# Recurrent stage of a two-layer Perceiver: weights by relu and exp of two differences, operands in PSUM, sums by TensorE

## What was changed

The two pairs of weights are now taken from two differences, `e = (w_exp + o) - k` and `d = (k + u) - o`: exp(-relu(-d)) and exp(-relu(d)) are the weights `Bc` and `A`, and likewise `A2` and `B2` from `e`. The maxima and the differences from them are gone, and GpSimd computes nothing in this stage. The keys and values are read where the projections left them in PSUM. Two sums, of the denominator and of the numerator, are made by TensorE, which multiplies both addends by the identity and accumulates in PSUM; the division reads the sums there. The projections' loops are exchanged, the receptance is mixed after the maxima, and the output products use four banks and wait for each channel half alone.

```diff
--- before.py
+++ after.py
@@ -377,17 +377,25 @@
 
             return score[m // 2 % 2][:, 512 * (m % 2):512 * (m % 2) + 512]
 
-        rw = {k: sem("rw_" + k) for k in "w tr trc y mx pj kv s pa ex o out res".split()}
+        rw = {k: sem("rw_" + k) for k in "w tr trc y mx pj sr s ex ad o out res".split()}
         rw_vec = at("rw_vec", 51200, [5, 2])
         rw_wexp = at("rw_wexp", 51216, [2])
         rw_rest = at("rw_rest", 51224, [3, 2])
         rw_nat = at("rw_nat", 40960, [4, 2, D])
         rw_W = at("rw_W", 23168, [4, 2, D])
         rw_y, rw_x = (at(f"rw_{k}", 3072 * n, [3, 2, B, S]) for n, k in enumerate("yx"))
-        rw_k, rw_v, rw_uk, rw_sr, rw_no, rw_A, rw_A2, rw_B2, rw_num, rw_den, rw_out = (
-            at(f"rw_{k}", 6144 + 1024 * n, [2, B, S]) for n, k in enumerate("k v uk sr no A A2 B2 num den out".split()))
+        rw_e, rw_d, rw_Bc, rw_sr, rw_bv, rw_A, rw_A2, rw_B2, rw_num, rw_den, rw_out = (
+            at(f"rw_{k}", 6144 + 1024 * n, [2, B, S]) for n, k in enumerate("e d Bc sr bv A A2 B2 num den out".split()))
         rw_o, rw_p, rw_q = (at(f"rw_{k}", 17408 + 1032 * n, [2, B, S + 1]) for n, k in enumerate("o p q".split()))
-        rw_Bc = rw_uk
+
+
+        def rw_product(n, m):
+
+            return (score[0][:, 512 * m:512 * m + 512], score[1][:, 512 * m:512 * m + 512], bank[2 + m][:])[n]
+
+        def by_batch(ap):
+
+            return ap.rearrange("p (b t) -> p b t", b=B)
 
 
         SL = 2 * TOK
@@ -736,13 +744,6 @@
                 pool.memset(rw_o[:, :, :, 0:1], NEG)
                 pool.memset(rw_p[:, :, :, 0:1], 0.0)
                 pool.memset(rw_q[:, :, :, 0:1], 0.0).then_inc(rw["s"], 1)
-                for m in range(2):
-                    pool.wait_ge(rw["s"], 3 * m + 3)
-                    pool.tensor_tensor(rw_A[:, m], rw_o[:, m, :, 0:S], rw_no[:, m], ALU.subtract).then_inc(rw["pa"], 1)
-                    pool.tensor_tensor(rw_Bc[:, m], rw_uk[:, m], rw_no[:, m], ALU.subtract).then_inc(rw["pa"], 1)
-                    pool.wait_ge(rw["ex"], 2 * m + 2)
-                    pool.wait_ge(rw["kv"], 5 + m)
-                    pool.tensor_tensor(rw_no[:, m], rw_Bc[:, m], rw_v[:, m], ALU.mult).then_inc(rw["pa"], 1)
 
             def chunk_mixture():
                 link(pool.iota(iota_s, pattern=[[1, SL]], base=0, channel_multiplier=0, allow_small_or_imprecise_dtypes=True))
@@ -1080,23 +1081,21 @@
                 for n in range(3):
                     for f in range(2):
                         act.activation(rw_y[:, n, f, :, 1:S], xt[:, f, :, 0:S - 1], ACT.Copy, scale=rw_rest[:, n, f:f + 1]).then_inc(rw["y"], 1)
+
+                def weights_of_maximum(m, count, diff, below, above):
+
+                    act.wait_ge(rw["s"], 3 * m + count)
+                    act.activation(below[:, m], diff[:, m], ACT.Relu, scale=-1.0)
+                    link(act.activation(above[:, m], diff[:, m], ACT.Relu))
+                    act.activation(below[:, m], below[:, m], ACT.Exp, scale=-1.0)
+                    act.activation(above[:, m], above[:, m], ACT.Exp, scale=-1.0).then_inc(rw["ex"], 1)
+
                 for m in range(2):
-                    act.wait_ge(rw["pj"], m + 1)
-                    act.activation(rw_k[:, m].rearrange("p b t -> p (b t)"), score[0][:, 512 * m:512 * m + 512], ACT.Copy).then_inc(rw["kv"], 1)
-                    act.activation(rw_uk[:, m].rearrange("p b t -> p (b t)"), score[0][:, 512 * m:512 * m + 512], ACT.Identity, bias=rw_vec[:, 1, m:m + 1]).then_inc(rw["kv"], 1)
-                for m in range(2):
-                    act.wait_ge(rw["pj"], m + 3)
-                    act.activation(rw_v[:, m].rearrange("p b t -> p (b t)"), score[1][:, 512 * m:512 * m + 512], ACT.Copy).then_inc(rw["kv"], 1)
-                for m in range(2):
-                    act.wait_ge(rw["s"], 3 * m + 4)
-                    act.activation(rw_A2[:, m], rw_A2[:, m], ACT.Exp)
-                    act.activation(rw_B2[:, m], rw_B2[:, m], ACT.Exp).then_inc(rw["ex"], 1)
-                    act.wait_ge(rw["pa"], 3 * m + 2)
-                    act.activation(rw_A[:, m], rw_A[:, m], ACT.Exp)
-                    act.activation(rw_Bc[:, m], rw_Bc[:, m], ACT.Exp).then_inc(rw["ex"], 1)
+                    weights_of_maximum(m, 3, rw_e, rw_A2, rw_B2)
+                    weights_of_maximum(m, 4, rw_d, rw_Bc, rw_A)
                 for m in range(2):
                     act.wait_ge(rw["pj"], m + 5)
-                    act.activation(rw_sr[:, m].rearrange("p b t -> p (b t)"), bank[2 + m][:], ACT.Sigmoid).then_inc(rw["kv"], 1)
+                    act.activation(rw_sr[:, m].rearrange("p b t -> p (b t)"), rw_product(2, m), ACT.Sigmoid).then_inc(rw["sr"], 1)
 
             def chunk_mixture():
                 act.wait_ge(LN[5]["xn"], LN[5].n("xn", TT))
@@ -1752,22 +1751,32 @@
             def rwkv():
                 pe.wait_ge(LN[4]["xT"], LN[4].n("xT", 2))
                 for n in range(3):
+                    for m in range(2):
+                        for f in range(2):
+                            pe.wait_ge(rw["mx"], 2 * n + f + 2)
+                            last = mm(rw_product(n, m), rw_W[:, n, f, 128 * m:128 * m + 128], rw_x[:, n, f].rearrange("p b t -> p (b t)"),
+                                      start=(f == 0), stop=(f == 1))
+                        last.then_inc(rw["pj"], 1)
+
+                def added(dst, first, second):
+
+                    mm(dst, ident[:], first.rearrange("p b t -> p (b t)"), start=True, stop=False)
+                    return mm(dst, ident[:], second.rearrange("p b t -> p (b t)"), start=False, stop=True)
+
+                for m in range(2):
+                    pe.wait_ge(rw["ex"], 2 * m + 2)
+                    pe.wait_ge(rw["ad"], 3 * m + 1)
+                    added(rw_product(0, m), rw_Bc[:, m], rw_den[:, m]).then_inc(rw["pj"], 1)
+                    pe.wait_ge(rw["ad"], 3 * m + 3)
+                    added(rw_product(1, m), rw_bv[:, m], rw_num[:, m]).then_inc(rw["pj"], 1)
+                pe.wait_ge(rw["sr"], 2)
+                for b in range(B):
                     for f in range(2):
-                        pe.wait_ge(rw["mx"], 2 * n + f + 2)
-                        for m in range(2):
-                            dst = (score[0][:, 512 * m:512 * m + 512], score[1][:, 512 * m:512 * m + 512], bank[2 + m][:])[n]
-                            last = mm(dst, rw_W[:, n, f, 128 * m:128 * m + 128], rw_x[:, n, f].rearrange("p b t -> p (b t)"), start=(f == 0), stop=(f == 1))
+                        pe.wait_ge(rw["o"], 2 * b + f + 1)
+                        for u in range(2):
+                            last = mm(bank[2 * b + u][:, 0:D], rw_out[:, f, b, 128 * u:128 * u + 128], rw_W[:, 3, f, :], start=(f == 0), stop=(f == 1))
                             if f == 1:
-                                last.then_inc(rw["pj"], 1)
-                for t in range(TT):
-                    b, u = t // 2, t % 2
-                    if u == 0:
-                        pe.wait_ge(rw["o"], 2 * b + 2)
-                    if t >= 2:
-                        pe.wait_ge(rw["res"], t - 1)
-                    for f in range(2):
-                        last = mm(bank[t % 2][:, 0:D], rw_out[:, f, b, 128 * u:128 * u + 128], rw_W[:, 3, f, :], start=(f == 0), stop=(f == 1))
-                    last.then_inc(rw["out"], 1)
+                                last.then_inc(rw["out"], 1)
 
             def chunk_mixture():
                 pe.wait_ge(cm["wr"], cm.n("wr", 16))
@@ -2344,53 +2353,61 @@
             def rwkv():
                 dve.wait_ge(rw["s"], 1)
                 xt = xnT.rearrange("p f (b t) -> p f b t", b=B)
-                for n in range(3):
+
+                def mixed(n):
+
                     for f in range(2):
                         dve.wait_ge(rw["y"], 2 * n + f + 2)
                         v.scalar_tensor_tensor(out=rw_x[:, n, f], in0=xt[:, f], scalar=rw_vec[:, 2 + n, f:f + 1],
                                                in1=rw_y[:, n, f], op0=ALU.mult, op1=ALU.add).then_inc(rw["mx"], 1)
 
                 def running_maxima(m):
-                    dve.wait_ge(rw["kv"], 2 * m + 2)
+
+                    keys = by_batch(rw_product(0, m))
+                    dve.wait_ge(rw["pj"], m + 1)
                     for b in range(B):
-                        last = v.tensor_tensor_scan(rw_o[:, m, b, 1:S + 1], rw_wexp[:, m:m + 1].broadcast_to([128, S]), rw_k[:, m, b, :],
+                        last = v.tensor_tensor_scan(rw_o[:, m, b, 1:S + 1], rw_wexp[:, m:m + 1].broadcast_to([128, S]), keys[:, b, :],
                                                     NEG, ALU.add, ALU.max)
                     last.then_inc(rw["s"], 1)
                     dve.wait_ge(rw["s"], 3 * m + 2)
-                    v.tensor_tensor(rw_no[:, m], rw_uk[:, m], rw_o[:, m, :, 0:S], ALU.max).then_inc(rw["s"], 1)
-                    v.scalar_tensor_tensor(out=rw_A2[:, m], in0=rw_o[:, m, :, 0:S], scalar=rw_wexp[:, m:m + 1],
```

(34 more changed lines are left out.)

## The program it belongs to

```python
def wkv(w, u, k, v):
    w_exp = -jnp.exp(w)
    ...
    def step(carry, kv_t):
        p, q, o = carry
        k_t, v_t = kv_t
        uk = u + k_t
        no = jnp.maximum(o, uk)
        A = jnp.exp(o - no)
        Bc = jnp.exp(uk - no)
        out = (A * p + Bc * v_t) / (A * q + Bc)
        wo = w_exp + o
        no2 = jnp.maximum(wo, k_t)
        A2 = jnp.exp(wo - no2)
        B2 = jnp.exp(k_t - no2)
        return ((A2 * p + B2 * v_t, A2 * q + B2, no2), out)
    ...
x_prev = jnp.pad(x, ((0, 0), (1, 0), (0, 0)))[:, :-1]
xk = x_prev + mix_k * (x - x_prev)    # xv and xr in the same way
k = jnp.einsum('btc,dc->btd', xk, Wk) # v from xv
sr = jax.nn.sigmoid(jnp.einsum('btc,dc->btd', xr, Wr))
rwkv = sr * wkv(w, u, k, v)
return jnp.einsum('btc,dc->btd', rwkv, Wo)
```

## Where the time went without the edit

| | |
|---|---|
| median of 3 runs | 1628.64 us (1623.82 to 1630.34) |
| the profiled execution's own time, its span | 1626.34 us, 1624.6 us |
| TensorE busy, share of the span | 1480.8 us, 91% |
| VectorE busy | 1032.5 us, 64% |
| ScalarE busy | 747.1 us, 46% |
| GpSimd busy | 539.7 us, 33% |
| mean granted clock of TensorE, of full | 0.955 |

### One profiled run, no edit

How to read it: one execution, slowest core, us unless ns; L and a number is a source line. 1 busy time by engine, 2 the same in 40 slices (tenths; PEclk the granted TensorE clock), 3 DMA queues, 4 the chain that set the end, 5 groups by cost and what they waited for, 6 DMA issues and landing times.

```text
span 1624.6 us, 25885 instructions
## 1 busy us (share of the span) xinstructions
PE 1480.8 (91%) x9887; PEld 1103.9 (68%) x9887; DVE 1032.5 (64%) x1593; ACT 747.1 (46%) x1005; POOL 539.7 (33%) x674
## 2 busy tenths in 40 slices
PE   6979999999999988799998887999999999993598
PEld 5768888787787757689997664556665554451497
DVE  5866667666564367566675997876866986028722
ACT  4535545554444425443342123555555565864020
POOL 1004543444456930000001403754644644742000
PEclk9989999999999999789999998999999999996599
DMA  4332434332334200023322222221112210000372
GB/s 176 148 109 86 127 95 146 114 122 86 99 97 104 53 28 1 27 78 103 103 85 71 104 78 104 78 78 52 54 58 74 78 53 2 1 1 0 104 242 82
DMA packets 68769, 134.25 MB, mean 83 GB/s; under 512 B 8963, under 2 KB 39221, under 8 KB 68661
## 3 DMA queue, kind: packets, MB, share of 16 engines
q1 hardware_dynamic: 68468, 132.74, 24.8%
q10 hardware_dynamic: 192, 0.05, 0.0%
HBM read 98.64 MB, written 17.30 MB: 71 GB/s over the span
## 4 chain that ended last, share of the span: by engine, by line
PE 78%; DVE 11%; ACT 3%; POOL 3%; issue 3%; DMA 2%; SPq 1%; ACTq 0%; DVEq 0%; POOLq 0%
PE bank L1183 14%; PE score L1418 8%; PE bank L1449 7%; PE bank L1433 6%; PE bank L1739 6%; PE score L1183 6%; PE bank L1247 5%; PE bank L1233 3%; PE score L1218 3%; PE score L1219 3%; PE bank L1462 2%; DVE mx L2078 2%; DVE mx L1919 2%; PE bank L1806 2%; PE bank L1816 2%
## 5 line engine op out<-in xcount | busy, mean ns | idle before, releaser
L926 ACT ACTIVATE P<-score 128x1024 f32<-128x1024 f32 x256 | 256.4, 1023 | 147.7 <-PE score L1418 147.6
L679 POOL CAST st<-ef 32x512 fp32r<-32x512 f32 x384 | 234.3, 610 | 262.7 <-PE score L1418 218.7
L2078 DVE TENSOR_REDUCE mx<-bank 128x1 f32<-128x512 f32 x384 | 246.6, 684 | 90.8 <-PE bank L1433 86.9
L1418 PE MATMUL score<-qs,st 97*128 97x512 f32 x512 | 174.1, 428 | 3.4 <-DMA qs<-shift 2.4
L1954 DVE TENSOR_REDUCE mx<-bank 128x1 f32<-128x512 f32 x192 | 123.6, 685 | 74.7 <-PE bank L1233 65.9
L638 POOL TENSOR_TENSOR sum<-sum,P 128x512 f32<-128x512 f32 x82 | 108.6, 1325 | 186.0 <-ACT P L840 186.0
L840 ACT ACTIVATE P<-score 128x1024 f32<-128x1024 f32 x128 | 129.5, 1025 | 69.6 <-PE score L1219 67.2
L1183 PE MATMUL bank<-w_split,c_hi 128*128 128x256 f32 x768 | 146.3, 290 | 0.7 <-ACT v L936 0.7
L1449 PE MATMUL bank<-P,v 128*17 128x256 f32 x2048 | 135.3, 384 | 0.0
L1218 PE MATMUL score<-qh,k 128*128 128x256 f32 x512 | 131.6, 290 | 3.7 <-ACT P L840 2.0
L1418 PEld LDWEIGHTS score<-qs,st 97*128 97x128 f32 x512 | 84.9, 191 | 69.9 <-ACT P L926 35.1
(11 more groups left out here) (373 smaller groups left out, 2718.1 us busy)
## 6 DMA issues: line engine op xcount, KB each, us to landing
c_hi<-split_ctx SPq DMA_DIRECT2D x48, 512.0 KB, 3.3
c_lo<-split_ctx SPq DMA_DIRECT2D x48, 512.0 KB, 4.9
w<-k SPq DMA_DIRECT2D x128, 128.0 KB, 3.6
arena<-in_L_ffn_W SPq DMA_DIRECT2D x16, 1024.0 KB, 5.3
c_in<-in_ctx SPq DMA_DIRECT2D x16, 512.0 KB, 3.9
split_ctx<-c_hi SPq DMA_DIRECT2D x16, 512.0 KB, 3.6
split_ctx<-c_lo SPq DMA_DIRECT2D x16, 512.0 KB, 4.8
w1raw<-in_L_ffn_w SPq DMA_DIRECT2D x8, 1024.0 KB, 4.7
```

Of the source, the lines that this page charges most:

```text
L679: pool.tensor_copy(st1[32 * block:32 * block + 32, k, :], ef1[rows, g % ERING, part, :].bitcast(F32)).then_inc(a[f"st{k}"], 16)
L926: act.activation(P1[:, index % PRING, :], score[n % 2][:], ACT.Exp).then_inc(a["p"], 1)
L1418: last = mm(score[n % 2][:, 512 * j:512 * j + 512], st1[0:97, pair, 128 * k:128 * k + 128], qs1[0:97, u % 2, 2 * pair:2 * pair + 2, :], st ...
L2078: v.tensor_reduce(mx1[:, u % 2, i, n:n + 1], bank_of(a, g + 1, f"m{n}")[:], AX.X, ALU.max).then_inc(a["red"], 1)
```

## Forecast, written ahead of the run

The prediction took VectorE's chain to bound a stretch of about 45 us near the end; 2.9 + 7.2 + 1.5 = 11.6 us gained, less 1.5 us for risk, gave 1618.5 us, range 1614.5 to 1623.5.

## Timing with the edit

New time over old: 0.9925, so faster.

The kernel now takes 1616.70 us (median of 5 runs, 1614.65 to 1618.75); the kernel before took 1626.73 us (5 runs, 1623.82 to 1630.34). The ratio is 0.9925, with a 95% interval of 0.9904 to 0.9947: 10.0 us less.

The account below looks back on a forecast made before the run.

Parts of the forecast that it names:

- Start: From the first projection to the first scan: fewer matmul records waited for and two ScalarE copies gone, 2.9 us less.
- two records of a matmul: Ahead of the first scan: the keys' first half waits for four records instead of six, 1.75 us less.
- Middle: From the first scan to the first reciprocal: VectorE's 24.2 us, partly stretched beside GpSimd, shrink by 7.2 us.
- the new list: VectorE up to the first reciprocal: six pairs of scans at 1.27 and fourteen passes at about 0.66, 16.9 us.
- the stretched pass of 1.83 us: VectorE pass before the first reciprocal: stretched beside GpSimd to 1.83 us, where a free one takes 0.69.
- ScalarE's four groups: Four groups of four passes at 0.6, about 12 us with links and one table load, staying just ahead of VectorE.
- End: Tail after the reciprocal rounds: last output product waits for no bank, half done early; 3.8 us becomes about 2.3, 1.5 less.
- The deduction of 1.5 us: Taken off the 11.6 us gain for TensorE's sums coming late at half clock and some slower reads.
- The way to a slower kernel: Eight table loads of 1.3 us, half-clock sums and slow PSUM reads eat everything: 1632 us; chance of slower 0.04.

## Afterwards

### Why the prediction was right

The main cause of the measured 10.0 us is that GpSimd computes nothing beside VectorE any more. The recurrent stage, from its first projection to its last residual addition, went from 44.95 us to 33.67, 11.28 less. With GpSimd's six passes left out of the kernel before, VectorE's unchanged list from the first scan to the first reciprocal took 18.05 us instead of 24.21. That is 6.16 of the 11.28 us, more than half.

- **What bounds the stage.** The prediction said that VectorE carries the chain there. It does: with the four sums put back on VectorE in the new kernel, the middle stretch (first scan to first reciprocal) grew by 2.73 us.
- **Start.** The forecast was 2.9 us, and it was 2.72. With TensorE's order changed alone in the old kernel, the first scan came 1.51 us earlier, where the prediction had 1.75 for two records of a matmul; the other 1.2 are the two ScalarE copies of 0.60 us that stood ahead of it.
- **Middle.** The forecast was 7.2 us, and it was 7.49: 6.16 from GpSimd's absence, and 18.05 - 16.72 = 1.33 from a VectorE list that is two passes shorter. The prediction took GpSimd's passes for a cost to VectorE, and this bore out twice more. Moved to VectorE, they made the middle 2.55 us shorter than on GpSimd, though each then costs VectorE (21.66 - 18.05) / 6 = 0.60 us. Six such passes put beside the new kernel made its middle 3.15 us longer. They cost half of the 6.16 us there, because two of them fell beside passes that read the keys in PSUM and were not held. So the two changes overlap: reading the keys in PSUM should already take part of the hold away, though no run has that alone.
- **How the middle was worked out.** The prediction added up the new list, 16.9 us, and did not size the hold by itself. 24.2 less 16.9 is 7.3 and not 7.2, and 1473.8 plus 16.9 is 1490.7 where it has 1490.9. It also read the stretched pass of 1.83 us against a free one of 0.69, which is another operation; the same one took 0.74 when free. None of these slips moves the forecast by more than 0.2 us. ScalarE's four groups, forecast at about 12 us, took 10.3 (1480.55 to 1490.82), and VectorE never waited for them.
- **End.** The forecast was 1.5 us. The tail behind the last gating was 3.8 us and is 1508.34 - 1505.75 = 2.59, where 2.3 were forecast, so 1.24 less. The last four records of the output products took 2.07 us, at half clock (granted 0.50 from 1501 to 1508). TensorE's order alone in the old kernel took 1.23 from the last stretch.
- **The deduction of 1.5 us** for late sums and slow reads was the term that missed. While TensorE made the sums it had full clock (granted 1.00 from 1487 to 1500), the sums delayed the end by 0.14 us, and reads of PSUM took no longer than reads of SBUF (0.75 us against 0.74 for the same kind of pass). The stage lost 11.28 us where 10.1 were forecast after the deduction, and 11.6 without it.
- **The whole time.** 1616.7 us is 1.8 below the forecast of 1618.5 and inside the range. The forecast started from a median of 1628.64 us, and five runs of the kernel before put it at 1626.73. That the whole kernel lost 10.0 us, nearly the 10.1 of the forecast, is in part luck: the stage lost more than that, and the interval of the ratio allows for 8.6 to 15.6 us.
- **The way to a slower kernel** that the prediction named, eight table loads by relu and exp in turn, did not come about: ScalarE loaded one table of 1.28 us in its four groups of relu and exp. The Trainium skill, page ScalarE: Activation LUTs, section Table sets: the hidden batching unit, says that cheap functions such as relu are in every set of tables; the trace agrees, with a single load between the relus at 1480.55 and the last exponential of that kind at 1490.21.

One cost of the new kernel looks avoidable. It mixes the receptance after the maxima, and these two passes take 1.32 us of VectorE's chain. VectorE stood idle for 1.95 us just ahead of its first scan, and the kernel before did this mixing there. The exponentials that the next scan needs ended at 1484.15 and that scan began at 1485.19, so mixing early again should give about 1.0 us; this is an estimate from these rows, and no run shows it.

### What to carry to other kernels

Work given to GpSimd beside a busy VectorE is not free: in the old kernel a 128x512 pass in float32 cost VectorE about 1.03 us on GpSimd (6.16 / 6) and 0.60 us on VectorE itself. Look in the timeline for VectorE rows twice as long as their twins, and lay GpSimd's rows beside them before counting passes. Passes that read one input from PSUM were not held up here, so leaving operands where TensorE wrote them saved more than the copy.

### What the runs showed of the hardware

- The hold depends on where VectorE's inputs lie: beside a GpSimd pass, scans over keys in PSUM took 1.25 us and scans with both inputs in SBUF 2.81 us in the same execution. With the keys in SBUF, the first kind took 2.33 us beside GpSimd.
- The one held up is not always VectorE: GpSimd's pass took 1.26 to 1.28 us in the rows where it was not held, and 1.70 us where VectorE's pass had begun 0.17 us ahead of it.
- The first sixteen records of the projections took 9.96, 8.52, 8.50 and 9.23 us in four kernels whose work ahead of them was alike. The granted clock at that place differs between executions: up to the first scan it was 0.50, 0.58 and 0.58 in the three of them where that scan reads the keys in PSUM, and it stood 3.79, 3.41 and 3.38 us after the first projection. What set it is not shown.
